# Window attention behind a group norm: attended values right behind the scores on TensorE, a filled aggregation, and the head sums' last addition on another engine

**Profiler page.** How to read it: one execution, slowest core, us unless ns; L and a number is a source line. 1 busy time by engine, 2 the same in 40 slices (tenths; PEclk the granted TensorE clock), 3 DMA queues, 4 the chain that set the end, 5 groups by cost and what they waited for, 6 DMA issues and landing times. The chain is left out here.

```text
span 675.1 us, 40119 instructions; the slowest of 8 cores (666.6 to 675.1 us)
## 1 busy us (share of the span) xinstructions
PE 567.2 (84%) x18466; PEld 478.6 (71%) x18466; DVE 511.1 (76%) x392; ACT 450.1 (67%) x642; POOL 529.9 (78%) x265
## 2 busy tenths in 40 slices
PE   0000067799999999999999999999999999999995
PEld 0000056678888888888888888888888888888873
DVE  3778846677888777777777778778888887777872
ACT  0000017678878888788877888888888888888761
POOL 0002006798999999999999999999999999999893
PEclk9999969999999999999999999999999999999997
DMA  8999800011333333333333333311111111111112
GB/s 244 327 339 330 302 2 3 3 52 34 93 87 85 83 96 95 95 95 96 96 95 96 95 95 95 96 48 48 50 48 48 48 48 48 48 48 48 48 52 97
DMA packets 12565, 65.01 MB, mean 96 GB/s; under 512 B 1392, under 2 KB 2288, under 8 KB 12528
## 3 DMA queue, kind: packets, MB, share of 16 engines
q1 hardware_dynamic: 12528, 64.56, 30.9%
HBM read 38.86 MB, written 25.69 MB: 96 GB/s over the span
## 5 line engine op out<-in xcount | busy, mean ns | idle before, releaser
L254 POOL TENSOR_TENSOR att<-expd,rden 128x1568 f32<-128x1568 f32 x64 | 226.9, 3546 | 1.2 <-DVE rden L554 1.2
L222 POOL TENSOR_TENSOR xn_low<-pixels,xn_high 128x784 fp32r<-128x784 f32 x64 | 119.3, 1865 | 85.8 <-ACT xn_high L274 85.8
L554 DVE RECIPROCAL rden<-den 128x392 f32<-128x392 f32 x64 | 166.0, 2594 | 0.3
L559 DVE TENSOR_TENSOR pixels<-ps_out,pixels 128x784 f32<-128x784 f32 x64 | 62.4, 975 | 116.9 <-PE ps_out L474 116.9
L240 POOL TENSOR_TENSOR half<-expd 128x784 f32<-128x784 f32 x64 | 119.1, 1860 | 3.2 <-ACT expd L340 2.4
L538 DVE TENSOR_REDUCE smax<-ps_scores 128x392 f32<-128x1568 f32 x64 | 110.9, 1733 | 12.2 <-PE ps_scores L445 12.2
L545 DVE TENSOR_TENSOR expd<-smax,ps_scores 128x1568 f32<-128x1568 f32 x64 | 114.4, 1787 | 2.2
L445 PEld LDWEIGHTS ps_scores<-queries,keys 32*64 32x64 f32 x8192 | 92.5, 130 | 20.9 <-issue 20.5
L445 PE MATMUL ps_scores<-queries,keys 32*64 32x49 f32 x8192 | 101.2, 228 | 3.5 <-issue 2.2
L474 PE MATMUL ps_out<-att_out,w_proj 128*128 128x392 f32 x256 | 96.4, 500 | 1.7 <-PEq L471 1.7
L340 ACT ACTIVATE expd<-expd 128x1568 f32<-128x1568 f32 x64 | 96.6, 1510 | 0.4 <-DVE expd L545 0.4
(11 more groups left out here) (46 smaller groups left out, 795.9 us busy)
## 6 DMA issues: line engine op xcount, KB each, us to landing
pixels<-x SPq DMA_DIRECT2D x47, 784.0 KB, 20.2
out<-pixels SPq DMA_DIRECT2D x31, 784.0 KB, 5.4
pixels<-x SPq DMA_DIRECT2D x4, 196.0 KB, 22.0
out<-pixels SPq DMA_DIRECT2D x2, 392.0 KB, 2.7
w_qkv<-w_qkv_t SPq DMA_DIRECT2D x1, 192.0 KB, 8.3
w_proj<-w_proj_t SPq DMA_DIRECT2D x1, 64.0 KB, 8.3
group<-group_mean SPq DMA_DIRECT2D x1, 64.0 KB, 8.4
```

What stands on the lines that cost most here:

```text
L222: pool.tensor_tensor(xn_low[:, u % RING, :], unit_pixels(u), plain(xn_high[:, u % RING, :]), ALU.subtract).then_inc(s_low, 1)
L254: pool.tensor_tensor(att[:, u % RING, :, :], expd[:, u % EXPS, :, :], rden[:, u % 2, :].unsqueeze(1).broadcast_to([P, NH, PN]), ALU.mult). ...
L554: dve.reciprocal(rden[:, u % 2, :], den[:, u % 2, :]).then_inc(s_r, 1)
```

**Starting point.**

| what | value |
|---|---|
| time, median of 3 runs | 695.91 us (678.18 to 730.44) |
| profiled execution, its own time | 676.95 us |
| its span, slowest of 8 cores | 675.1 us (cores 666.6 to 675.1) |
| busy: PE, PEld | 567.2 us (84%), 478.6 us (71%) |
| busy: DVE, ACT, POOL | 511.1 us (76%), 450.1 us (67%), 529.9 us (78%) |

**Reference program.**

```python
def conv_ref(x, w_qkv, w_proj):            # 7 x 7 windows, 4 heads of 32 channels
    ...
    qkv = jnp.einsum('bcxy,oc->boxy', xw, w_qkv).reshape(Bwin, 3 * C, N)
    q, k, v = jnp.split(qkv.transpose(0, 2, 1), 3, axis=2)
    ...
    scores = jnp.einsum('bnhd,bmhd->bnmh', q, k) * scale
    attn = jax.nn.softmax(scores, axis=-1)     # over the last axis: the four heads
    out = jnp.einsum('bnmh,bmhd->bnhd', attn, v)
    ...
    return jnp.einsum('bchw,oc->bohw', out, w_proj)

x = x + conv_ref(_gn(x), w_qkv, w_proj)    # _gn: 32 groups of 4 channels, over all pixels
```

**Change tried.** TensorE's order of stages becomes project, first queries, second values, second keys, scores, attend, second queries, first values, first keys, with new offsets; the two shared banks change roles; ScalarE's order of copies follows. VectorE takes the last addition of the sum over the heads (`sum_heads`) from GpSimd, which changes its order as well. The filler matmuls (`keep_warm`) are wider, start two strips earlier, and ten are added behind the last statistics, where VectorE aggregates. The small results of the group statistics are written to `ps_out`, and TensorE no longer waits for the copy of the bias.

```diff
     EXPS = 4
     assert NUNIT * UTOK == PIXELS and STRIPS * STRIP == PIXELS and STRIPS == 2 * SLOTS
-    WARM_COUNT, WARM_COEF = 14, 12
+    WARM_COUNT, WARM_MEAN, WARM_COEF = 24, 10, 4
     DEV, SPREAD, GROUP_STEPS = 1, 2, 4
     COEF_STEPS = 2
...
                 pool.tensor_tensor(half[:, :, :], a[:, 0:2, :], a[:, 2:4, :],
                                    ALU.add).then_inc(s_half, 1)
-            def sum_heads(u):
-                pool.wait_ge(s_half, u + 1)
-
-                need(pool, s_r, u - 1)
-                pool.tensor_tensor(den[:, u % 2, :], half[:, 0, :], half[:, 1, :],
-                                   ALU.add).then_inc(s_den, 1)
-
             def normalise_attention(u):
                 pool.wait_ge(s_r, u + 1)
...
@@ -259,7 +252,7 @@
                 if u >= RING:
                     low_part(u)
-            steps([(normalise_attention, -2), (next_low_part, 3), (sum_halves, 0), (sum_heads, 0)])
+            steps([(next_low_part, 3), (normalise_attention, -2), (sum_halves, 0)])
...
@@ -270,7 +263,7 @@
             def high_part(u):
                 loaded(u)
-                need(act, s_k_ps, 2 * (u - RING + 1))
+                need(act, s_q_ps, 2 * (u - RING + 1))
                 act.activation(xn_high[:, u % RING, :], unit_pixels(u), ACT.Copy).then_inc(s_xh, 1)
...
-                copy_k(u, 0, ps_even, s_even)
+                copy_k(u, 0, ps_odd, s_odd)
             def copy_first_q(u):
-                copy_q(u, 0, ps_odd, s_odd)
+                copy_q(u, 0, ps_even, s_even)
             def copy_second_q(u):
-                copy_q(u, 1, ps_even, s_even)
+                copy_q(u, 1, ps_odd, s_odd)
...
@@ -347,38 +340,40 @@
                                ps_o[:, :, 0:PN].rearrange("p j (a n) -> p j a n", n=N),
                                ACT.Copy).then_inc(s_o, 1)
-            steps([(copy_attended, -4), (copy_second_k, 0), (copy_second_v, -3), (copy_first_k, 1),
-                   (next_high_part, 2), (copy_first_q, 1), (exp, -1), (copy_second_q, 1),
-                   (copy_first_v, -2), (normalise, -1)])
+            steps([(copy_second_k, 0), (copy_second_v, -4), (exp, -2), (copy_attended, -5),
+                   (copy_second_q, 0), (next_high_part, 2), (copy_first_v, -3), (copy_first_k, 1),
+                   (copy_first_q, 1), (normalise, -2)])
...
                 for _ in range(matmuls):
-                    pe.matmul(ps_odd[:, 0:2 * C], xn_high[:, 0, 0:C], xn_high[:, 0, 0:2 * C],
+                    pe.matmul(ps_odd[:, 0:TOK], xn_high[:, 0, 0:C], xn_high[:, 0, 0:TOK],
                               start=True, stop=True)
             pe.wait_ge(s_xh, 1)
-            pe.wait_ge(s_bn, STRIPS - 2)
+            pe.wait_ge(s_bn, STRIPS - 4)
             keep_warm(WARM_COUNT)
+            pe.wait_ge(s_bn, STRIPS)
+            keep_warm(WARM_MEAN)
+
             pe.wait_ge(s_w, 48)
             pe.wait_ge(s_mv, 1)
-            pe.matmul(ps_even[:, GCOL:GCOL + 1], group[:, :], mv[:, 0:1], start=True,
+            pe.matmul(ps_o[:, 0, GCOL:GCOL + 1], group[:, :], mv[:, 0:1], start=True,
                       stop=True).then_inc(s_gm, 1)
             pe.wait_ge(s_c, SPREAD)
...
             for w in range(2):
-                mm = pe.matmul(ps_even[:, GCOL - w:GCOL - w + 1], w_qkv[:, w * C:(w + 1) * C],
...
             pe.wait_ge(s_wl, 1)
-            pe.wait_ge(s_bias, 1)
             def three_passes(ps, w, u, o):
...
             def first_k(u):
                 pe.wait_ge(s_low, 1).then_inc(s_low, -1)
                 if u > 0:
-                    pe.wait_ge(s_even, 1).then_inc(s_even, -1)
-                three_passes(ps_even, 1, u, 0).then_inc(s_k_ps, 1)
+                    pe.wait_ge(s_odd, 1).then_inc(s_odd, -1)
+                three_passes(ps_odd, 1, u, 0).then_inc(s_k_ps, 1)
             def first_q(u):
                 if u > 0:
-                    pe.wait_ge(s_odd, 1).then_inc(s_odd, -1)
-                three_passes(ps_odd, 0, u, 0).then_inc(s_q_ps, 1)
+                    pe.wait_ge(s_even, 1).then_inc(s_even, -1)
+                three_passes(ps_even, 0, u, 0).then_inc(s_q_ps, 1)
+
+            def second_k(u):
+                pe.wait_ge(s_even, 1).then_inc(s_even, -1)
+                three_passes(ps_even, 1, u, 1).then_inc(s_k_ps, 1)
             def second_q(u):
-                pe.wait_ge(s_even, 1).then_inc(s_even, -1)
-                three_passes(ps_even, 0, u, 1).then_inc(s_q_ps, 1)
-
-            def second_k(u):
                 pe.wait_ge(s_odd, 1).then_inc(s_odd, -1)
-                three_passes(ps_odd, 1, u, 1).then_inc(s_k_ps, 1)
+                three_passes(ps_odd, 0, u, 1).then_inc(s_q_ps, 1)
             def first_v(u):
                 pe.wait_ge(s_xn, 1).then_inc(s_xn, -1)
-                if u != NUNIT - 3:
-                    pe.wait_ge(s_odd, 1).then_inc(s_odd, -1)
-                project_v(u, 0, ps_odd).then_inc(s_v_ps, 1)
+                pe.wait_ge(s_even, 1).then_inc(s_even, -1)
+                project_v(u, 0, ps_even).then_inc(s_v_ps, 1)
             def second_v(u):
-                if u < NUNIT - 3:
-                    pe.wait_ge(s_even, 1).then_inc(s_even, -1)
-                project_v(u, 1, ps_even).then_inc(s_v_ps, 1)
+                pe.wait_ge(s_odd, 1).then_inc(s_odd, -1)
+                project_v(u, 1, ps_odd).then_inc(s_v_ps, 1)
             def scores(u):
-                if u == NUNIT - 1:
-                    pe.wait_ge(s_odd, 1).then_inc(s_odd, -1)
+
                 if u > 0:
                     pe.wait_ge(s_free, 1).then_inc(s_free, -1)
                 for a in range(PAIRS):
...
             def attend(u):
-                if u >= NUNIT - 4:
+                if u == NUNIT - 1:
                     pe.wait_ge(s_even, 1).then_inc(s_even, -1)
-                if u == NUNIT - 1:
                     pe.wait_ge(s_odd, 1).then_inc(s_odd, -1)
                 pe.wait_ge(s_att, 1).then_inc(s_att, -1)
                 if u > 0:
...
                 mm.then_inc(s_p, 1)
             def step(t):
-                for stage, offset in ((attend, -4), (second_v, -3), (second_k, 0), (project, -4),
-                                      (first_k, 1), (first_q, 1), (scores, 0), (second_q, 1),
-                                      (first_v, -2)):
+                for stage, offset in ((project, -5), (first_q, 1), (second_v, -3), (second_k, 1),
+                                      (scores, 0), (attend, -4), (second_q, 1), (first_v, -2),
+                                      (first_k, 2)):
                     if 0 <= t + offset < NUNIT:
                         stage(t + offset)
             FULL = 5
-            TURNS = (NUNIT - 1 - FULL) // 2
-            for t in range(-1, FULL):
+            TURNS = (NUNIT - 2 - FULL) // 2
+            for t in range(-2, FULL):
                 step(t)
             with pe.Fori(0, TURNS):
                 step(FULL)
                 step(FULL + 1)
-            for t in range(FULL + 2 * TURNS, NUNIT + 4):
+            for t in range(FULL + 2 * TURNS, NUNIT + 5):
                 step(t)
         @block.vector
...
@@ -541,13 +532,19 @@
             def subtract_max(u):
                 dve.wait_ge(s_max, u + 1)
-                need(dve, s_den, u - EXPS + 3)
+
+                need(dve, s_half, u - EXPS + 3)
                 dve.tensor_tensor(expd[:, u % EXPS, :, :],
                                   smax[:, :].unsqueeze(1).broadcast_to([P, NH, PN]),
                                   ps_s[:, :, 0:PN], ALU.subtract).then_inc(s_sub, 1)
                 if u < NUNIT - 1:
                     dve.wait_ge(s_sub, u + 1).then_inc(s_free, 1)
+            def sum_heads(u):
+                dve.wait_ge(s_half, u + 1)
+                dve.tensor_tensor(den[:, u % 2, :], half[:, 0, :], half[:, 1, :],
+                                  ALU.add).then_inc(s_den, 1)
+
             def reciprocal(u):
                 dve.wait_ge(s_den, u + 1)
@@ -558,7 +555,7 @@
                 px = unit_pixels(u).rearrange("p (o t) -> p o t", o=2)
                 dve.tensor_tensor(px, ps_o[:, :, 0:TOK], px, ALU.add).then_inc(s_res, 1)
-            steps([(reciprocal, -2), (max_of_heads, 0), (subtract_max, 0), (add_residual, -3)])
+            steps([(add_residual, -5), (reciprocal, -2), (max_of_heads, 0), (subtract_max, 0), (sum_heads, -1)])
 def kernel(x, L0_conv_w_qkv, L0_conv_w_proj):
```

More of the change, by code:

```diff
@@ L319, in copy_first_k @@
             def copy_first_k(u):
-                copy_k(u, 0, ps_even, s_even)
+                copy_k(u, 0, ps_odd, s_odd)
             def copy_first_q(u):
-                copy_q(u, 0, ps_odd, s_odd)
+                copy_q(u, 0, ps_even, s_even)
             def copy_second_q(u):
-                copy_q(u, 1, ps_even, s_even)
+                copy_q(u, 1, ps_odd, s_odd)
             def copy_first_v(u):
-                copy_v(u, 0, ps_odd, s_odd)
+                copy_v(u, 0, ps_even, s_even)
             def copy_second_v(u):
-                copy_v(u, 1, ps_even, s_even)
```

(23 more changed lines are left out.)

**Effect.** Change in run time: +3.2%.

The change made the kernel slower: 699.55 us (697.9 to 700.24, 4 runs), 1.032 times the kernel before (95% interval 1.029 to 1.036), about 22 us. The median of the kernel before was 687.04 us beside it because two of its four runs were disturbed; the ratio leaves those out, and beside the experiments it had medians of 676.0 to 677.9 us, which is the level to compare with.

The account below looks back on a forecast made before the run. The prediction took TensorE's own instruction stream to bound the steady stretch. It summed 677 - 12 (units) - 1.5 (start) = about 664 us, added 2 us for waits not seen, and gave 666 us as likeliest, range 652 to 686.

Parts of the forecast that it names:

- 0.2 us x 60 units: Steady stretch: attended values behind the scores shed one way in and one out, 0.2 us per unit, 12 us in all.
- the start: Before the steady stretch: work during the aggregation keeps the clock up and the bias wait goes, 1 to 2 us once.
- TensorE's own instruction stream is the limit: Steady stretch: TensorE, busy 259.54 of 260 us, sets the pace; a faster VectorE or GpSimd alone buys nothing.
- No direct gain: Half sums' addition moved to VectorE: 1.03 us off GpSimd, VectorE up to about 7.4 us per unit, no direct gain.
- 0.1 us for each way in and out of the small matmuls: TensorE at shape changes around the scores: about 0.1 us lost each way; the attended values pay the same.
- The addition on VectorE: Half sums' addition on VectorE: estimated 0.45 us, a quarter of the subtraction's 1.787 us.
- The way to a slower kernel: Right after the pair, ScalarE makes TensorE wait for a bank: 0.5 us per unit, 695 us; slower by over 2%, 0.10.

**Why the prediction was wrong.**

The prediction was 666 us, with 652 to 686; measured were 699.55 us against 677 before, 3.2% slower. Two words recur below: the pair is the group of scores (128 small matmuls) with the group of attended values (128 more) right behind it, and a maximum is VectorE's first operation on a unit's scores.

**The main cause.** The kernel after loses about 33 us while its pipeline fills and empties (12.9 from the first to the ninth unit, 5.0 from the 62nd to the last, 14.9 behind the last) and wins only 10.2 us between. In these parts TensorE's steps are written out instead of running in its loop, and its instructions have to be fetched. In the new order 256 small matmuls, scores and attended values, stand behind one another; TensorE stops in their middle for up to 2.5 us at a time, where in the loop it never stops, and often runs on at the lower clock. Such pauses in filling and emptying add up to 21.6 us, against 5.0 before, and the granted clock there is 0.77 and 0.81, against 0.98 and 0.91. That the pauses are late fetches is read from the traces: each of the 13 in the kernel after and the 6 in the kernel before ends 2.3 to 3.7 us behind the microsecond in which a 16 KB packet of instructions falls. That written-out steps in this order are so dear is shown by one experiment: with three turns of the loop written out and nothing else changed, the kernel of the change went from 699.55 to 733.79 us, 5.7 us a step; the kernel before, treated alike, went to 690.95 us, 2.3 us a step. The change also leaves more of them, 15 steps outside the loop for 11, and 23 instruction pieces for 18. The six steps more brought 14 pieces more in each kernel, so a piece costs 2.4 us after and 1.0 before, and an estimate from these runs is 23 x 2.4 - 18 x 1.0 = 37 us, for 33 measured. By steps the same estimate gives 15 x 5.7 - 11 x 2.3 = 60 us, far too much, as many of the steps in filling and emptying are not full; so the size is only roughly accounted for. The place of the loss fits: of the 12.9 us of the filling 10.4 fall in its last four units, in which the attended values have joined the scores. The 2.5 us of its first four have mostly another cause, the clock, which was still at 0.50 from 95 to 115 us. Waits on semaphores are none: in filling and emptying together they took 8.8 us after and 9.1 before.

**The step that failed** was the scope of the sum: "0.2 us x 60 units", the start, and nothing else. It took the steady stretch for the kernel. The 11 steps outside the loop, and the four new ones (two by the offsets of two ahead and five behind, two by one turn less of the loop), were not priced, although the timeline before had pauses of that kind there already (4.2 us in the filling, up to 1.24 us each).

**"TensorE's own instruction stream is the limit" was right** for the steady stretch. With VectorE busy 254.54 of 260 us or, with the addition on GpSimd, 217.19, the period stayed at 8.46 us. "No direct gain" from moving the addition was right too: with it moved back to GpSimd the changed kernel took 698.52 us, within the spread of its runs without that.

**The gain per unit was 0.14 us, not 0.2, and came from elsewhere.** The prediction took 0.1 us for each way in and out of the small matmuls, for the attended values as well. In the timeline before, first values ahead of the attended values held for 0.99 us, where after, ahead of a three-pass group, they hold for 0.93; second values behind the attended values took 0.91, so the way out cost nothing: 0.06 us for both ways together. The way from the second keys to the scores still holds 0.27 us, and the one out of the pair 0.28, where they were 0.28 and 0.29. Most of the rest is the projection: from its start to the second matmul behind it were 1.67 us before and 1.49 us after; neither trace lists a wait there, and why it fell isn't shown. Three-pass groups that now stand alone take back a part. Of the 10.2 us won between the ninth and the 62nd unit, about 8 are the shorter period, and about 2 come from five units of the kernel before that took 8.9 to 9.3 us; the part of the prediction's 12 us that came true is thus about two thirds, and mostly for another reason than the one it gave.

**The addition on VectorE was mis-sized**, 1.449 us for 0.45: it often begins under a GpSimd operation and ends only behind it, up to 3.69 us in the emptying. A quarter of the subtraction was no measure, since the subtraction reads PSUM and the addition reads two operands from SBUF. The Trainium skill, page "SBUF — State Buffer", section "SBUF: two separate sides", describes this as an exclusive lock on a port pair of the two engines, taken by a VectorE operation with two SBUF inputs and held for the whole instruction; the traces agree, with 1.449 us on average for the addition, 0.57 where it ran alone, and 3839 ns for GpSimd's multiplication, 3553 with the addition back on GpSimd. It cost at most 1.0 us, the difference between the two medians.

**The filler has the opposite sign.** The prediction expected 1 to 2 us from work during the aggregation. With the old filler the changed kernel took 696.27 us, 3.3 us less than with the new one. From 95 to 110 us the granted clock was 0.50 to 0.62 on all cores after the change, 0.81 to 1.00 before, and 0.72 to 1.00 in the new order with the old filler.

**The way to a slower kernel was misnamed.** The prediction gave 695 us for it, near the measured time, but by ScalarE making TensorE wait in every unit. There is no such wait in the steady stretch, which is faster, so that the number came close by luck.

**What stays open.** With the second queries and first values put between scores and attended values in the steps outside the loop, the changed kernel took 695.12 us, only 4.4 us less. Its pauses fell by 8.1 us, but the projection, now close behind the attended values, waited 4.7 us more for ScalarE's copy of them; an order that avoids both was not tried. In the order with the groups apart a full step written out still costs 3.9 us, 1.6 more than in the order before, although 1.6 us of full-size matmuls separate the groups, as before the change. That wait makes up little of it there (1.1 us in 60), and what the rest is was not found. TensorE also waits seven times for 0.77 us for a bank in the first units, but waits on semaphores are no longer in sum than before the change, and these don't occur in the six steps. The one attempt to take the fetches away, with the small matmuls of the written-out steps in short loops, took 718.36 us because those loops were slow themselves. That late fetches make the pauses thus rests on their times in the traces, not on a run without them. In filling and emptying together TensorE is idle for 16 us more and busy for 21 us more than before with nearly the same matmuls; how much of the lower clock behind the 21 us is due to the pauses and how much to the start is not separated.

**What to carry to other kernels.**

Price the steps outside a hardware loop by themselves: read a stretch of filling and of emptying beside the steady one, and look for "issue" pauses inside groups of matmuls that wait for nothing. A denser order of small matmuls that wins in the loop may lose more where it is written out (here 33 us for 10), and a software pipeline made longer by two offsets writes out more of it; count the steps that remain outside. A cheap probe is to take a few turns from the loop: here that alone gave 2.3 or 5.7 us a step.

**What the runs showed of the hardware.**

- Written-out groups of 128 small matmuls, 1.54 us long in the loop, paused for 0.3 to 2.5 us beside a 16 KB fetch of instructions, in the kernels before and after; a full step fetches 14 / 6 = 2.3 pieces. A pause ended 2.3 to 3.7 us behind the start of the microsecond of the packet. In the loop of the kernel after no group paused; in that of the kernel before two did, 0.7 us in all, with no such packet near.
- By these counts a piece holds about 250 instructions, an estimate: 290 matmuls and as many weight loads a step, divided by 2.3. A group of 128 small matmuls with its loads is thus about one piece in 1.5 us, and the pair of groups uses up two in some 3 us, about the time from a packet to the end of a pause.
- A loop of 16 small matmuls, run seven times, made a group last 3.56 us instead of 1.54: about 0.3 us per turn, as much as the pauses it was to avoid.
- Fillers raised the clock only for themselves: 24 matmuls that ended 2.4 us before the aggregation and ten in it (2.04 us for ten) left the passes behind the weights at 0.33 us each, the lower level of 1.2 GHz, until 116 us. In the kernel before, with the shorter filler, the passes were back at 0.18 us by 101 us.
- The addition of 128 x 392 elements on VectorE took 0.57 us alone and up to 3.69 us beside GpSimd.
